# Moving the row norm, the routing and the slot scatter of a mixture of experts into the attention loop ahead of it

## The chip, the cores and the metric

The kernel runs on one core of one Trainium2 chip. Its engines are TensorE (PE), VectorE (DVE), ScalarE (ACT), GpSimd (POOL) and SyncE (SP), which work in parallel and wait for each other on semaphores; 16 DMA engines move data. The metric is the device time of one execution in microseconds. The kernel before takes 3004.46 us, the median of three runs (3000.68 to 3006.87).

## The reference

```python
x = x + tanh(g_xattn[0]) * L0_xattn(ctx, layernorm(x))   # perceiver attention, 8 heads of 128, keys: x rows and ctx rows
x = x + tanh(g_ffn[0])   * L0_ffn(layernorm(x))
x = x + tanh(g_xattn[1]) * L1_xattn(layernorm(x), ctx)   # strided attention, 16 heads of 16
x = x + tanh(g_ffn[1])   * L1_ffn(layernorm(x))          # softmax, best 2 of 8 experts, and a shared one

def L0_ffn(xf):                                   # xf: 3584 rows of 256
    scores = sigmoid(xf @ router_w.T)             # 64 experts
    sb  = scores + e_bias                         # in 8 groups of 8
    grp = top_k(sb.reshape(S, 8, 8), 2)[0].sum(-1)      # the two best of a group
    gmask = best 4 groups of grp
    topk_idx = top_k(where(gmask, sb, -inf), 8)[1]
    w = scores at topk_idx;  w = w / (w.sum(-1) + 1e-20)
    # each chosen expert: (silu(x @ gate) * (x @ up)) @ down, 128 wide; its rows gathered, sorted by expert
    routed = sum over the 8 of w * expert(x)
    shared = silu(xf @ sh_gate) * (xf @ sh_up) @ sh_down      # 512 wide
    return shared + routed
```

x is 32 batches of 112 rows of 256 numbers, ctx 32 batches of 375 rows. All is fp32.

## The kernel before

`build` calls four stages one after the other: `perceiver_attention` (152 to 1230 us and a start-up before it), `grouped_sigmoid_ffn` (to 2205 us), `strided_attention` and `softmax_top2_ffn`. The change touches the first two; the third only reads slot numbers and weights that they wrote. Products of fp32 precision are made from high and low fp32r parts, three products each, so most tensors have a `_hi` (made by ScalarE) and a `_lo` (made by VectorE or GpSimd).

**perceiver_attention** runs `attention_pipeline`: one step per batch, each engine with its own `step`. A step works on several batches at once: `s` is the current one, `t` the one before it, `f`, `g` and `e` those one, two and three ahead. The 896 rows of a batch (8 heads of 112 queries) are cut in R=7 tiles of 128 `r`, and all engines walk r = 0 to 6. Per tile TensorE makes `scores`, VectorE takes `row_max` (L582), ScalarE the exponential (`probs`, L477, with its sum in `rowsum`), VectorE the reciprocal and `norm_probs` (L588, L590), TensorE `turn`s the probabilities (L682) and ScalarE and VectorE take their high and low parts (L470, L595). Beside these the step holds, for batch `t`, the weighted rows (`px`), the output rows and the residual (`x_res`, L644, stored to `x1` by ScalarE), and for `f`, `g`, `e` the norms and turns of the next inputs. Steps alternate between even and odd batches: the odd one holds the query and key products of the next pair, so it is the longer one. A product tile of PSUM, `fill_ps`, has banks that these uses share in turn. The steps n=-3 to 1 and the last five are written out, those between are a hardware loop over pairs. SyncE loads the context, latents and residual rows, and in each step writes 1.4 MB of zeros into `xs` (`slots_in`), 46 MB in all.

**grouped_sigmoid_ffn** has three parts.
1. A block in which `norm_and_turn` (L817) loads all 28 tiles of 128 rows (`X`), makes the row norm `z` and its turned high and low parts `zT`, and the router's logits; then VectorE alone does the routing for all rows at once (L1975 to L2066): the sigmoid scores and bias, the best two of each group, the best four groups, the best eight experts (`chosen`), a running count over tiles, each row's rank in its expert (by bf16 products with a strictly upper matrix `before` and with ones), and the slot `first row of the expert + rank`. An expert's rows start at a multiple of 256, right behind the last expert's. The expert of each slot tile goes out to memory (`tile_experts`, L1929) and comes back as one row (`g_tile_expert`, L1931).
2. `dense_experts` (L962): four shared experts of 128, each over seven blocks of 512 rows. Per block TensorE makes gate, up and down products, ScalarE and VectorE the activation, the product `L_h` (L1124), its low part `L_h_lo` (L1054), and VectorE adds the result to `X` (L1109). Its helper hooks are used here: GpSimd does `write_slots` (L2113 to L2124), for each of the 28 tiles eight indirect DMAs that scatter `z` rows to their slots in `xs`, so `split_h` and `split_weights` go to VectorE (`pool_work`); VectorE does `slot_weights` (L2126) after its last block, three operations on 128x1792 numbers for each of the eight choices; SyncE stores slots and weights (`store_slots`, L2134).
3. `routed_experts` (L1666): 176 tiles of 256 slots. SyncE's `load` (L1726 to L1734) issues a tile's rows (256 KB, at a place known from the tile's number), reads the tile's expert into a register (`value_load`, L1733) and issues the expert's weights (384 KB) from there; `store` (L1736) writes the result to `ys` (`slots_out`). In the loop each pass of SyncE does `load(t)` and `store(t-6)`.

## Time and profile before

| | us |
|---|---|
| median of three runs | 3004.46 |
| profiled execution, its own time | 2998.6 |
| its span in the profile | 2996.9 |
| attention, first to last residual (with its start-up) | to 1229 |
| norm, turn, routing (first part of the grouped experts) | 1230 to 1353 |
| shared experts | 1353 to 1475 |
| scatters that outlast them | 1475 to 1668 |
| slot tiles | 1668 to 2205 |
| strided attention and last experts | 2205 to 2997 |

Over the span TensorE is busy 81% of the time, VectorE 60%, GpSimd 48% and ScalarE 39%. These shares are averages over stages with different limits; the rows below are cut by stage. Of the engines' names in rows, PEld is TensorE's loading of weights, SPq the DMA issues and register instructions of SyncE; `x` and a number count instructions, and what stands in brackets behind an instruction is the idle time before it and what ended it. PEclk is the clock that TensorE was granted, as a share of 2.4 GHz.

### The profile page before, as it was taken

What the parts mean: (1) busy time and instruction counts of PE and PEld (TensorE: products, weight loads), DVE (VectorE), ACT (ScalarE), POOL (GpSimd) and SP (SyncE); (2) the same over time, 40 slices, a digit from 0 to 9 for tenths busy, and PEclk for the clock granted to TensorE, in tenths of its full rate; (3) what the DMA queues carried; (4) which work ended last, traced back from release to release, by engine and by line L of the source; (5) the groups of instructions that cost most, each with busy time, mean ns of one, the idle gap of its engine ahead of it and who ended that gap; (6) DMA issues with size and microseconds to landing.
All of it is one profiled execution on the core that took longest, in us unless ns stands there. A gap on an engine that the chain in (4) does not pass through costs nothing. (4 is left out here: it accounts for less than half of the span.)

```text
span 2996.9 us, 51610 instructions
## 1 busy us (share of the span) xinstructions
PE 2436.3 (81%) x15726; PEld 2188.4 (73%) x15726; DVE 1812.2 (60%) x4175; ACT 1156.4 (39%) x2459; POOL 1433.2 (48%) x1351
## 2 busy tenths in 40 slices
PE   4799999999999999609600699999967888849999
PEld 4699999999998989508500588888866766628887
DVE  3677777777777776586830355555546666555555
ACT  2344444444444444203100466666642222223332
POOL 0323322332232222107877788888867777513333
PEclk8899999999999999859855799999988778769999
DMA  2211111112111120103225799999974444320001
GB/s 78 81 62 58 58 58 61 58 61 75 62 58 59 63 75 26 54 1 130 97 100 164 230 301 297 298 299 299 296 223 128 126 127 131 98 67 17 11 10 50
DMA packets 263759, 340.53 MB, mean 114 GB/s; under 512 B 41740, under 2 KB 214632, under 8 KB 263688
## 3 DMA queue, kind: packets, MB, share of 16 engines
q1 hardware_dynamic: 230850, 272.81, 29.2%
q0 software_dynamic: 23040, 58.75, 6.4%
q10 hardware_dynamic: 9798, 8.08, 0.9%
q8 instruction: 38, 0.62, 0.1%
q14 instruction: 33, 0.27, 0.0%
HBM read 199.22 MB, written 136.55 MB: 112 GB/s over the span
## 5 line engine op out<-in xcount | busy, mean ns | idle before, releaser
L1759 POOL TENSOR_TENSOR r_w_lo<-r_w_raw,r_w_hi 128x768 fp32r<-128x768 f32 x176 | 325.0, 1847 | 103.6 <-ACT r_w_hi L1778 102.4
L477 ACT ACTIVATE probs<-score_ps,nmax 128x487 f32<-128x487 f32 x224 | 149.7, 668 | 513.0 <-DVE nmax L582 513.0
L1796 DVE TENSOR_TENSOR r_xT_lo<-r_turn_ps,r_xT_hi 128x512 fp32r<-128x512 f32 x176 | 121.8, 692 | 323.5 <-ACT r_xT_hi L1773 323.5
L2118 POOL DMA_INDIRECT slots_in<-g_z_now,g_slot_now x224 | 241.7, 1079 | 157.7 <-DMA g_slot_now<-g_slot 89.7
L1426 POOL DMA_INDIRECT c_got<-slots_out,c_slot x256 | 251.6, 983 | 77.0 <-issue 68.1
L1818 PE MATMUL r_turn_ps<-g_ident,r_rows 128*128 128x128 f32 x704 | 107.1, 275 | 197.7 <-DMA r_rows<-slots_in 197.7
L1778 ACT ACTIVATE r_w_hi<-r_w_raw 128x768 fp32r<-128x768 f32 x176 | 148.6, 845 | 294.8 <-DMA r_w_raw<-in_L_ffn_packed 294.4
L1818 PEld LDWEIGHTS r_turn_ps<-g_ident,r_rows 128*128 128x128 f32 x704 | 82.0, 142 | 198.6 <-DMA r_rows<-slots_in 198.5
L74 PE MATMUL r_up_ps<-r_xT_hi,r_w_hi 128*128 128x256 f32 x704 | 200.6, 285 | 1.1 <-POOL r_w_lo L1759 1.1
L76 PE MATMUL r_up_ps<-r_xT_hi,r_w_lo 128*128 128x256 f32 x704 | 200.4, 285 | 0.0
L75 PE MATMUL r_up_ps<-r_xT_lo,r_w_hi 128*128 128x256 f32 x704 | 200.3, 285 | 0.0
L595 DVE TENSOR_TENSOR pT_lo<-turn_ps,pT_hi 125x512 fp32r<-125x512 f32 x224 | 153.1, 684 | 77.1 <-ACT pT_hi L470 77.1
L74 PE MATMUL fill_ps<-pT_hi,xn_hi 125*128 125x448 f32 (+1 forms) x512 | 189.1, 369 | 2.9 <-issue 2.5
L74 PE MATMUL score_ps<-xT_hi,qk_hi 128*128 128x488 f32 x448 | 190.8, 426 | 0.0
L76 PE MATMUL fill_ps<-pT_hi,xn_lo 125*128 125x448 f32 (+1 forms) x512 | 187.3, 366 | 0.0
L75 PE MATMUL fill_ps<-pT_lo,xn_hi 125*128 125x448 f32 (+1 forms) x512 | 186.9, 365 | 0.0
L1054 POOL TENSOR_TENSOR L_h_lo<-L_h,L_h_hi 128x512 fp32r<-128x512 f32 x70 | 90.7, 1296 | 191.4 <-ACT L_h_hi L1092 191.4
L76 PE MATMUL score_ps<-xT_hi,qk_lo 128*128 128x488 f32 x448 | 173.0, 386 | 0.0
L75 PE MATMUL score_ps<-xT_lo,qk_hi 128*128 128x488 f32 x448 | 172.4, 385 | 0.0
L590 DVE TENSOR_SCALAR probs<-probs,rinv 128x487 f32<-128x487 f32 x224 | 164.9, 736 | 8.0
L595 DVE TENSOR_TENSOR px_lo<-fill_ps,px_hi 128x448 fp32r<-128x448 f32 x128 | 79.5, 621 | 140.9 <-ACT px_hi L470 140.1
L453 POOL TENSOR_TENSOR xn_lo<-ln,xn_hi 112x256 fp32r<-112x256 f32 x32 | 23.6, 738 | 291.1 <-ACT xn_hi L470 291.1
(349 smaller groups left out, 8226.5 us busy)
## 6 DMA issues: line engine op xcount, KB each, us to landing
r_w_raw<-in_L_ffn_packed SPq DMA_DIRECT2D x176, 384.0 KB, 4.1
slots_in<-zeros SPq DMA_DIRECT2D x32, 1408.0 KB, 9.5
r_rows<-slots_in SPq DMA_DIRECT2D x176, 256.0 KB, 4.3
slots_out<-r_y SPq DMA_DIRECT2D x176, 256.0 KB, 4.3
ctx_raw<-in_ctx SPq DMA_DIRECT2D x32, 375.0 KB
c_cT<-in_ctx_T SPq DMA_DIRECT2D x32, 368.0 KB, 3.3
c_got<-slots_out,c_slot POOLq DMA_INDIRECT x256, 2.7
L_w_raw<-in_L_ffn_packed SPq DMA_DIRECT2D x10, 384.0 KB, 3.1
```

The costliest lines, as they stand in the source:

```text
L74: nc.tensor.matmul(out, lh, rh, start=start, stop=False)
L75: nc.tensor.matmul(out, lh, rl, start=False, stop=False)
L76: return nc.tensor.matmul(out, ll, rh, start=False, stop=stop)
L477: nc.scalar.activation(probs[n][:, :], score_ps[:, n, 0:KEYS], ACT.Exp, bias=nmax[:, n:n + 1], accum_out=rowsum[:, n:n + 1]).then_inc(exp_ ...
L590: nc.vector.tensor_scalar(probs[n][:, :], probs[n][:, :], rinv[:, n:n + 1], None, MUL).then_inc(probs_done, 1)
L595: nc.vector.tensor_tensor(dst[1], src, dst[0].bitcast(F32), SUB).then_inc(done, 1)
L1426: nc.gpsimd.indirect_dma_start(out=got[p][k][:, :], out_offset=None, in_=ys, in_offset=bass.IndirectOffsetOnAxis(ap=slot_now[p][:, k:k + 1 ...
L1759: nc.gpsimd.tensor_tensor(lo[:, :], buf(w_raw, d)[:, :], hi[:, :].bitcast(F32), SUB).then_inc(w_done, 1)
L1778: nc.scalar.activation(buf(w, d)[0][:, :], buf(w_raw, d)[:, :], ACT.Copy).then_inc(w_hi_done, 1)
L1796: nc.vector.tensor_tensor(lo[:, :], turn_ps[:, a.off % 2, :], hi[:, :].bitcast(F32), SUB).then_inc(x_done, 1)
L1818: last = nc.tensor.transpose(turn_ps[:, a.off % 2, n * SLOTS + s * 128:n * SLOTS + (s + 1) * 128], buf(rows, a)[:, s, n * 128:(n + 1) * 12 ...
L2118: nc.gpsimd.indirect_dma_start(out=xs, out_offset=bass.IndirectOffsetOnAxis(ap=slot_now[n][:, k:k + 1], axis=0), in_=z_now[n][:, :], in_of ...
```

## The change

It takes the first part of `grouped_sigmoid_ffn` and its scatters into the attention's steps.

- **Steps.** `step` now gets `near(k)`, the batch k away from the current one. Steps -3 to 9 are written out, and at the end five more steps follow (TAIL=6), in which the last batches' routing and scatters run.
- **Row norm,** for batch `u` (two behind): VectorE `row_stats` at r=2 and `row_shift` at r=4, GpSimd `row_rstd`, ScalarE `z` at r=6. SyncE stores `z` to memory (`z_rows`) and loads it back for the scatter (`z_now`).
- **Routing,** for pairs of batches. In even steps TensorE turns `z` (`rows_turn`, r=4), ScalarE copies `zT` (r=5), TensorE makes the logits in fp32 (`logits`, r=5), ScalarE takes exp(-logit). In the next odd step VectorE makes `choose`, 26 linked operations spread over r=0 to 5. In the next even one TensorE makes the ranks (`ranks`, r=0), and VectorE `place`s at r=1, 2, 4 and 6: rank plus next slot of the expert, slot numbers, and slot weights by eight weighted sums a batch. Each link waits for the one before it.
- **Scatter.** GpSimd issues the eight indirect DMAs of batch `v`, four at one place of its step and four at another. SyncE stores `zT`, slot numbers and weights.
- **Regions.** Each expert has its own region of 3584+256 rows in `xs`, so a row's place in `xs` is known before all rows are counted. The 46 MB of zeros are gone.
- **norm_probs** of tile r moves from the start of step part r+1 to the end of part r, behind the routing's operations.
- **grouped_sigmoid_ffn** now begins with a block that loads `zT`, `X`, the slot numbers and the counts, splits `zT` (ScalarE high, VectorE low), and makes from the counts, for each slot tile, its expert and its first row (`tile_place`, 2x256 numbers, out to memory and back). In the shared experts SyncE first writes 256 rows of zeros behind each expert's last row (`fill_tiles`, 64 DMAs with a register read each), VectorE turns the slot numbers from places in `xs` to places in `ys` in its first blocks (`move_slots`), SyncE stores them at the end (`finish_slots`), and GpSimd makes the low parts again.
- **Slot tiles.** `load` reads a second register, the tile's first row, ahead of the row load.

```diff
+    for n in range(-3, 10):
         known(n)
-    with eng.Fori(0, (nb - 6) // 2) as i:
-        for off in (2, 3):
-            step(off % 2, *(Batch(i, off + k) for k in (0, -1, 1, 2, 3)))
-    for n in range(nb - 4, nb + 1):
+    with eng.Fori(0, (nb - 4 - 10) // 2) as i:
+        for off in (10, 11):
...
+                    if odd and near(-5) is not None:
+                        pair = near(-5)
+                        wait_apart(sp, zT_done, pair.pair(1, 1), sp_passed)
+                        sp.dma_start(zT_rows[:, :, bass.ds(pair.count(Q), Q2)], zT[:, :, :]).then_inc(zT_stored, 16)
+                    if odd and v is not None:
+                        wait_apart(sp, route, v.pair(LINKS, LINKS), sp_passed)
...
+                            for dst, src in ((slots_out, slot), (weights_out, slot_weight)):
+                                sp.dma_start(dst[at(v, 2), :, :].rearrange("a q k -> q a k"), src[:, :, :]).then_inc(slots_stored, 16)
+                    if w is not None:
+                        p = w.parity
+                        if not w.first(2):
+                            wait_apart(sp, sent[p], w.uses() * TOP, sp_passed)
+                        wait_apart(sp, z_stored[p], w.uses(1), sp_passed)
+                        sp.dma_start(z_now[p][:, :], z_rows[at(w), :, :].rearrange("a q d -> q (a d)")).then_inc(z_back[p], 16)
+                    if u is not None:
+                        wait_apart(sp, z_done, u.count(1, 1), sp_passed)
+                        sp.dma_start(z_rows[at(u), :, :].rearrange("a q d -> q (a d)"), z[:, u.parity, :]).then_inc(z_stored[u.parity], 16)
...
-                        share = zeroed.shape[0] // NB
-                        sp.dma_start(zeroed.rearrange("(b k p) d -> b p k d", b=NB, p=128)[at(s), :, :, :].rearrange("a p k d -> p (a k) d"),
-                                     zeros[:, :].unsqueeze(1).broadcast_to([128, share // 128, D])).then_inc(zeros_out, 16)
...
+                def scatter(v, start, stop):
+                    p = v.parity
+                    if start == 0:
+                        wait_apart(pool, route, v.pair(LINKS, NUMBERED), pool_passed)
+                        wait_apart(pool, z_back[p], v.uses(1), pool_passed)
+                    for k in range(start, stop):
+                        nc.gpsimd.indirect_dma_start(out=xs, out_offset=bass.IndirectOffsetOnAxis(ap=slot[:, p, k:k + 1], axis=0),
+                                                     in_=z_now[p][:, :], in_offset=None).then_inc(sent[p], 16)
...
+                        if r == 5 and turned is not None:
+                            act.wait_ge(zT_mm, turned.pair(1, 1))
...
+                            nc.scalar.activation(zT[:, :, :], zT_ps, ACT.Copy).then_inc(zT_done, 1)
+                        if r == 6 and u is not None:
+                            act.wait_ge(f_shift_done, u.count(1, 1))
...
+                            nc.scalar.activation(z[:, u.parity, :], x_res[u.parity][:, :], ACT.Identity, bias=f_shift[:, 0:1],
+                                                 scale=f_rstd[:, 0:1]).then_inc(z_done, 1)
...
+                        if r == 6 and turned is not None:
+                            act.wait_ge(logits_mm, turned.pair(1, 1))
...
+                            nc.scalar.activation(odds[:, :, :], logit_ps, ACT.Exp, scale=-1.0).then_inc(odds_done, 1)
...
+                def choose(pair, r, links):
+
+                    if r == 0:
+                        dve.wait_ge(odds_done, pair.pair(1, 1))
+                        if not pair.first(2):
+                            links.after()
+                        links.done(V.tensor_scalar(score[:, :, :], odds[:, :, :], 1.0, None, ADD))
+                        links.after()
+                        links.done(V.reciprocal(score[:, :, :], score[:, :, :]))
...
+                        links.after(dve_passed)
+                        for b in range(2):
+                            last = V.max(best[:, b, :], top1[:, b, :])
+                        links.done(last)
...
+                def place(pair, r, links):
+
+                    if r == 1:
+                        dve.wait_ge(rank_mm, pair.pair(1, 1))
+                        if pair.first(2):
+                            dve.wait_ge(regions_ok, 1)
+                        links.done(V.tensor_tensor(rank[:, :, :], ahead_ps, both(next_slot), ADD))
+                        links.after()
+                        links.done(V.tensor_tensor(next_slot[:, :], next_slot[:, :], here_ps, ADD))
+                        assert links.n == COUNTED
...
+                        if not pair.first(2):
+                            dve.wait_ge(slots_stored, pair.pair(32))
+                            for p in range(2):
+                                dve.wait_ge(sent[p], pair.uses() * TOP)
+                        links.done(V.tensor_scalar(slot[:, :, :], best[:, :, :], -1.0, None, ADD))
...
+                        for k in range(TOP):
+                            last = V.scalar_tensor_tensor(out=unused[k], in0=rank[:, b, :], scalar=best[:, b, k:k + 1], in1=score[:, b, :],
+                                                          op0=ALU.is_equal, op1=MUL, accum_out=slot_weight[:, b, k:k + 1])
...
-                            norm_probs(t, R - 1)
-                        if r >= 1 and s is not None:
-                            norm_probs(s, r - 1)
                         if s is not None:
                             row_max(s, r)
+                        if chooses is not None:
+                            choose(chooses, r, links)
+                        if places is not None:
+                            place(places, r, links)
...
+                        if s is not None:
+                            inverse(s, r)
+                            norm_probs(s, r)
...
+                def ranks(pair, s):
+
+                    pe.wait_ge(route, pair.pair(LINKS, CHOSEN))
+                    if s is not None:
+                        pe.wait_ge(qk_done, s.pair(QK8, 7))
+                    nc.tensor.matmul(ahead_ps[:, 0, :], before[:, :], chosen[:, 0, :], start=True, stop=True)
+                    nc.tensor.matmul(ahead_ps[:, 1, :], before[:, :], chosen[:, 1, :], start=True, stop=False)
+                    nc.tensor.matmul(ahead_ps[:, 1, :], every[:, :], chosen[:, 0, :], start=False, stop=True)
+                    for b in range(2):
+                        last = nc.tensor.matmul(here_ps, every[:, :], chosen[:, b, :], start=b == 0, stop=b == 1)
...
+                    for c in range(CC):
+                        for b in range(2):
+                            last = nc.tensor.transpose(zT_ps[:, c, b * Q:(b + 1) * Q], z[:, b, c * 128:(c + 1) * 128], ident[0:Q, 0:Q])
...
+                    for b in range(2):
+                        for c in range(CC):
+                            last = nc.tensor.matmul(logit_ps[:, b, :], zT[:, c, b * Q:(b + 1) * Q], router[:, c, :], start=c == 0, stop=c == CC - 1)
...
-                sp.dma_start(buf(rows, t)[:, :, :], xs_v[bass.ds(t.count(1), 1), :, :, :].rearrange("a p s d -> p (a s) d")
+                first = sp.value_load(tile_place[0:1, 1, bass.ds(t.count(1), 1)], min_val=0, max_val=xs.shape[0] - SLOTS)
+                sp.dma_start(buf(rows, t)[:, :, :], xs[bass.ds(first, SLOTS), :].rearrange("(s p) d -> p s d", p=128)
...
-                expert = sp.value_load(tile_expert[0:1, bass.ds(t.count(1), 1)], min_val=0, max_val=packed.shape[0] - 1)
+                expert = sp.value_load(tile_place[0:1, 0, bass.ds(t.count(1), 1)], min_val=0, max_val=packed.shape[0] - 1)
...
+                    for b in range(NBLK):
+                        sp.dma_start(zT_raw[:, :, cols(b)], zT_rows[:, :, cols(b)]).then_inc(raw_in[b], 16)
...
+                        sp.dma_start(slot[:, :, :], slots_made.rearrange("(t p) k -> p t k", p=128)).then_inc(x_in_sem, 16)
+                    sp.dma_start(X[:, :, :], x_in.rearrange("(t p) d -> p t d", p=128)).then_inc(x_in_sem, 16)
...
+                        sp.dma_start(places.rearrange("a j p -> p a j"), place_i[:, :, :]).then_inc(places_out, 16)
...
+                    for b in range(NBLK):
+                        act.wait_ge(raw_in[b], 16)
+                        nc.scalar.activation(zT[0][:, :, cols(b)], zT_raw[:, :, cols(b)], ACT.Copy).then_inc(hi_done, 1)
...
+            def fill_tiles(sp):
+                for e in range(NR):
+                    end = sp.value_load(ends[0:1, e:e + 1], min_val=0, max_val=NR * REGION - SLOTS)
+                    sp.dma_start(xs[bass.ds(end, SLOTS), :].rearrange("(s p) d -> p s d", p=128),
+                                 zeros[:, :].unsqueeze(1).broadcast_to([128, SLOTS // 128, D])).then_inc(filled, 16)
...
+                if n < TOP:
+                    chain.link(nc.vector.tensor_tensor(hit[:, :, :], slot_f[:, :, n:n + 1].broadcast_to(EACH_ROW),
+                                                       regions[:, :].unsqueeze(1).broadcast_to(EACH_ROW), ALU.is_ge))
+                    chain.link(nc.vector.tensor_tensor(hit[:, :, :], hit[:, :, :], less[:, :].unsqueeze(1).broadcast_to(EACH_ROW), MUL))
+                    chain.link(nc.vector.tensor_reduce(moved[:, :, n:n + 1].rearrange("p t a -> p (t a)"), hit[:, :, :], AX.X, ADD))
```

## Rows read from the trace of the kernel before

**Rows 1.** Windows by stage: start:end, us, busy us and count per engine, PEclk, DMA, GB/s

```profile
152.00:1208.00 1056.00, 1036.80 (x6713) 958.80 (x6712) 750.57 (x1730) 477.35 (x1119) 305.85 (x289) 1.00 0.18 59
1230.00:1353.00 123.00, 26.61 (x136) 16.39 (x136) 95.57 (x368) 17.62 (x30) 10.51 (x21) 0.64 0.13 42
1353.00:1475.00 122.00, 120.57 (x672) 105.10 (x672) 84.23 (x172) 36.78 (x60) 94.09 (x90) 0.99 0.35 116
1475.00:1668.00 193.00, 0.00 (x0) 0.00 (x0) 49.53 (x27) 0.00 (x0) 147.65 (x134) 0.51 0.38 121
1668.00:2205.00 537.00, 488.75 (x3796) 454.17 (x3797) 292.50 (x516) 353.59 (x692) 439.07 (x345) 0.99 0.97 296
```

**Rows 2.** Timeline at three edges: start, us, engine, line, operation, operands

```profile
1228.77 0.48 DVE L644 SCALAR_TENSOR_TENSOR x_res<-fill_ps,gate_a,x_res 112x256 f32<-112x256 f32 x1 [4.48 <-PE fill_ps L76]
...
1347.15 0.83 SPq L1028 DMA_DIRECT2D L_w_raw<-in_L_ffn_shared  x2
...
1667.82 0.38 SPq L1729 DMA_DIRECT2D r_rows<-slots_in  x1
```

**Rows 3.** Windows of one odd and one even batch of the attention loop

```profile
622.95:662.23 39.28, 39.11 (x269) 36.63 (x269) 28.78 (x74) 18.60 (x45) 10.05 (x11) 1.00 0.18 58
662.23:690.50 28.27, 27.20 (x169) 24.84 (x168) 19.70 (x42) 11.85 (x27) 10.99 (x9) 1.00 0.21 69
```

**Rows 4.** Register read of L1733 (ns min/median/max, starts), and SyncE's timeline at 1671 us

```profile
L1733 SPq TENSOR_LOAD <-g_tile_expert x176: 268/828/1143, 1668.2 to 2202.6; - x176
...
1671.28 0.44 SPq L1729 DMA_DIRECT2D r_rows<-slots_in  x1
1672.47 0.36 SPq L1734 DMA_DIRECT2D r_w_raw<-in_L_ffn_packed  x1
1672.87 0.43 SPq L1729 DMA_DIRECT2D r_rows<-slots_in  x1
```

**Rows 5.** GpSimd's scatter L2118: one in the timeline, and landing of all 224

```profile
1590.17 0.96 POOL L2118 DMA_INDIRECT slots_in<-g_z_now,g_slot_now  x1 [0.30 <-issue]
...
DMA to landing us min/median/max: 2.4/2.4/6.7
```

**Rows 6.** Window while 28 row tiles load, and SyncE's wait for the places

```profile
1240.00:1244.00 4.00, 0.09 (x1) 0.12 (x2) 3.90 (x18) 0.20 (x1) 2.61 (x4) 0.50 1.07 358
...
SPq L1931 <- DMA tile_experts<-g_expert_i: 9.8, 1, 9.8
```

**Rows 7.** Timelines of VectorE (three) and GpSimd (the last experts' stage)

```profile
1478.02 2.03 DVE L2131 TENSOR_TENSOR g_hit<-g_hit,g_score 128x1792 f32<-128x1792 f32 x1
...
1411.17 0.69 DVE L1124 TENSOR_TENSOR L_h<-L_gated,L_up_ps 128x512 f32<-128x512 f32 x1 [0.59 <-issue]
...
1413.17 1.65 DVE L1109 SCALAR_TENSOR_TENSOR g_X<-L_down_ps,L_weight,g_X 128x256 f32<-128x256 f32 x4
...
2806.12 1.30 POOL L1054 TENSOR_TENSOR L_h_lo<-L_h,L_h_hi 128x512 fp32r<-128x512 f32 x1 [2.94 <-ACT L_h_hi L1092]
```

**Rows 8.** VectorE's timeline in the routing, and one reciprocal of the loop

```profile
1333.81 0.29 DVE L2051 TENSOR_TENSOR g_passed<-g_upto,g_tile_no 128x128 f32<-128x128 f32 x1
...
1326.13 0.33 DVE L2030 RECIPROCAL g_total<-g_total 128x28 f32<-128x28 f32 x1
...
603.51 0.15 DVE L588 RECIPROCAL rinv<-rowsum 128x1 f32<-128x1 f32 x1
...
1339.33 3.65 DVE L2064 MAX8 g_best<-g_work 128x8 f32<-128x64 f32 x28
```

**Rows 9.** VectorE's timeline in the strided attention: statistics of 112 rows

```profile
2500.26 0.43 DVE L1518 BATCH_NORM_STATS2 c_stats<-c_x_in 112x6 f32<-112x256 f32 x1
```

**Rows 10.** TensorE's timeline in the strided attention: fp32 transposes and products

```profile
2503.11 0.41 PE L1631 MATMUL c_ps<-c_ident,c_z 112*128 112x112 f32 x2 [0.84 <-ACT c_z L1472]
...
2501.14 1.14 PE L1588 MATMUL c_ps<-c_w,c_cT 128*92 128x64 f32 x12
```

**Rows 11.** The normalisation of probabilities by source line: ns min/median/max

```profile
L590 DVE TENSOR_SCALAR probs<-probs,rinv x224: 472/474/3027, 103.7 to 1214.2; 128x487 f32<-128x487 f32 x112
```

634 lines of the change are left out of this document (363 added, 271 removed).

## The prediction

> **What bounds the kernel now.** I read the stages first: busy times of each engine in windows that I cut where the chain of work changes hands [rows 1]. In the attention loop TensorE is busy 1036.8 of 1056 us at clock 1.00, VectorE 71%, GpSimd 29%: TensorE bounds it. From 1230 to 1353 (norm, turn, routing) TensorE has 26.6 us of work and VectorE 95.6. From 1353 to 1475 the shared experts run, TensorE bound. From 1475 to 1668 TensorE does nothing: GpSimd alone issues slot scatters. From 1668 to 2205 the 176 slot tiles run with the DMA engines at 0.97. Then the edges of the stretch that the change rebuilds [rows 2]: the attention's last addition ends at 1229.3, the shared experts' first weights are issued at 1347.2, the first slot rows at 1667.8. So 438.6 us lie between the attention's end and the slot tiles.
>
> Next one pair of batches of the loop [rows 3]: 39.3 us for the odd batch and 28.3 for the even one. VectorE has 28.8 and 19.7 us of work in them, so 10.5 and 8.6 us of room.
>
> Last SyncE in the slot tiles [rows 4]. The register read of the tile's expert (L1733) starts 176 times between 1668.2 and 2202.6: one tile per 3.05 us, the quicker first ones among them. It takes 0.27 us at the least, as at the stage's start, and 0.83 us in the median. SyncE has next to no waits in that stage, so its instructions fill the 3.05 us, and 0.56 us of them is a read that waits for something, most likely for the DMAs issued just before. DMA engines and SyncE are both close to the bound; either can set the pitch.
>
> **The change, part by part.** All is summed against the profiled execution: span 2996.9, own time 2998.6, which is 5.9 below the median of 3004.5.
>
> *What goes.* The 438.6 us stretch. Its 224 scatters on GpSimd cost 0.96 + 0.30 us each [rows 5], 283 us, of which 193 lie bare behind the experts.
>
> *What stands in its place,* in order of time from the last addition:
> - Drain of five more pipeline steps. GpSimd sets it. The scatters of batches 27 to 31 are 40 of 1.26 us, 50.4 us [rows 5]. They begin about 6 us late, because the last row norm (steps r=0 to 2 of the routing of pair 28 stand ahead of it on VectorE) is queued before them on GpSimd. In between, the slot numbers of batch 30 overwrite those of 29, so VectorE waits for the landing, 2.4 us and half a us more, and at the end the last one lands, 2.4. With 1 us of ending: 63 us. VectorE's own work of those steps, two routings, is some 30 us and lies beside it.
> - The second block. It loads zT and X, 7.3 MB, at 358 GB/s [rows 6]: 21 us, and with starting up and changing block 26. The table of places is written behind these loads on the same queue. The old one, 256 numbers of 4 bytes, took 9.8 us to land [rows 6]; the new one has 512, so between 10 (if the time is fixed) and 20: I take 18, since its packets are the only work there. Reading it back 3. The table's arithmetic (some 20 small operations, 10 us) and the seven splits of zT hide under the loads. 47 us, or 38 to 52.
> - To the first product: from the weights' issue at 1347.2 to 1353, 6 us [rows 1, 2], and one more because GpSimd makes the low part (its 128x512 takes 1.30 against VectorE's 0.69 [rows 7]). 7 us.
> - The shared experts. 28 blocks took 122 us [rows 1], 4.36 each. Now VectorE moves the slots in the first eight blocks: three operations of 2.03 + 0.03 us, with 0.69 for h and 1.65 for the addition [rows 7]: 8.5 us per block, so 68 instead of 35, and 5 us to the first h. SyncE meanwhile issues 64 fills with a register read each. A read with its arithmetic and one DMA issue took 1.19 us at the stage's start [rows 4], so 77 us; expert 2's weights stand behind them, and ScalarE waits for these in expert 1's third block, which is reached at about 75 us. These two delays lie on each other. 73 + 19 blocks of 4.36 = 155 us. If the fills take their full writing time at a poor rate instead, 110 us, it is 190.
> - Last stores: X, then the slot numbers, then the change of block: 14 us.
>
> Sum 63 + 47 + 7 + 155 + 14 = 286, against 438.6: **153 us less** (110 to 175).
>
> *The attention loop* is where it is paid back. Per pair VectorE gets in the odd batch the choice of experts. In it 128x128 costs 0.29 us; a reciprocal 0.15 for 1 number and 0.33 for 28, hence 6.5 ns a number and 0.97 for 128; a maximum of 64 0.13 [rows 8]. With 0.035 us for each link: 1.6, 1.6, 1.1, 0.6, 1.7 and 1.6 us in r=0 to 5, 8.2 us, another 0.7 where a second semaphore is counted. Row statistics and shift: 0.43 us [rows 9] + 0.16 + 0.15 + 0.16 = 0.9 for each batch. So the odd batch goes from 28.8 to 38.6 of 39.3 us. The even one gets the places (two of 0.29, one 0.2, maxima 0.33, 16 weighted sums of 0.16 to 0.2: 4.3) and goes from 19.7 to 25 of 28.3. TensorE gets its work in the even batch alone: two transposes took 0.41 us, twelve fp32 products of 64 columns 1.14 [rows 10]. Four transposes 0.7, four products 0.8 with their own start, five bf16 products 0.4: 1.9 us, straight on the bound. The routing is written between the row maximum and the first wait for ScalarE, so it falls into idle time. That the normalisation moves to the end of the same step takes away TensorE's waits for probs; it is idle for 19.2 us in the whole loop [rows 1], so this is under 1.3 us a pair. At 98% VectorE will not hide all: I take 2 us in the odd batch and 2 in the even one, 4 us in 14 pairs: **56 us more**. The bounds are 2 us a pair (28, TensorE's work alone) and 9 (126, below). Queued behind VectorE's new waits are the row maximum and the low parts that TensorE's banks wait for. GpSimd gets 20 us more a pair on 21 of 68: it stays beside. SyncE, past which z, zT and slot numbers are moved, has seven more transfers a pair and waits there for ScalarE's z, ahead of the next context load, which has a batch to spare. The 46 MB of zeros that go were not on the path.
>
> *The slot tiles.* Each tile has one more register read, ahead of its row load. Unblocked it adds 0.78 us (1.19 us between the two issues that hold a read, 0.41 between two that hold none [rows 4]). The steady read has 0.56 us of waiting in it. If that waiting shrinks by as much as the new read brings, 0.22 us a tile is left; if not, 0.78. Neither is shown. I take 0.43, near the middle, as the new read stands behind the store and will wait for a part of it: 172 tiles, **74 us more** (38 to 134).
>
> The Trainium skill bears on this term ("DMA: Bandwidth & Descriptors", Latency and other measured facts): it gives a floor of about 600 ns for a tensor_load. The trace disagrees, with 270 ns at the least. By the page's figure the term would be an estimated 0.33 us higher a tile than the unblocked one, 190 us, and the whole 93 us slower; I don't use it.
>
> Sum: -153 + 56 + 74 = -23. Own time 2975.6; at the level of the median **2981 us**.
>
> **The rivals.**
> - *All of it hides.* SyncE's waiting shrinks fully (38) and the loop pays TensorE's work alone (28): -87, 2917. For it: the DMA share of 0.97, which says the engines and not SyncE set the pitch. Against: SyncE has next to no wait in its loop. Chance 0.22.
> - *SyncE becomes the slot tiles' bound,* on the other side: every read waits for the DMAs in front of it, and 0.78 us a tile stays. -153 + 56 + 134 = +37, 3041. It decides from a pitch of 3.05 + 97/172 = 3.61 us. For it: the read takes its 0.27 us only while few transfers are under way. Chance 0.17.
> - *The fills hold up expert 2:* +40, 3021. Chance 0.07.
> - The forecast: 0.37.
>
> **How the numbers follow.** A measurement of this kernel tells 0.2%, 6 us, from no change. The forecast's own range is 2945 to 3015. Faster: all of the first rival, 0.31 of the forecast's 0.37, 0.04 of the others: 0.57. Same 0.06. Slower 0.37. The range takes in the first rival's centre and both slow ones': 2900 to 3070.
>
> **What would show it.** The pair's length in the loop, 71.5 us against 67.6, and VectorE's idle time in odd batches; 63 us from the last addition to the block's end with GpSimd scattering throughout; the pitch of L1733's successor, 3.5 us; the shared experts at 155 us with blocks of 8.5 us at first. Wrong if the pitch stays below 3.3 or passes 3.61, if a pair takes over 73 us, or if the clock, 0.99 in the slot tiles [rows 1], falls there because TensorE pauses longer.

## The result, and the profile after

The changed kernel takes 2952.39 us (median of four runs, 2951.26 to 2959.23), the kernel before 3005.66 (four runs): a ratio of 0.9828, 95% interval 0.9807 to 0.9850. That is 53 us less where 23.5 less was forecast. The direction was right and the time lies in the range, but the gain is more than twice the forecast one.

The profiled execution of the changed kernel has a span of 2957.2 and took 2959.2 us, 6.8 above its kernel's median, while that of before (span 2996.9, time 2998.6) lay 7.1 below the median of its four runs. So the profiles differ by 39.7 us and the medians by 53.3: 14 of the 30 us that the forecast missed lie in which executions were profiled, and in no stage. Between the two profiles the stages compare like this (edges as in [rows 2]: the last addition of the attention, the issue of the shared experts' first weights, their first product and last addition, the first and the last issue of slot rows):

| stage, us | before | after | forecast |
|---|---|---|---|
| to the attention's last addition | 1229.3 | 1284.1 (+54.8) | +56 |
| drain of the pipeline | | 66.4 | 63 |
| second block | | 38.0 | 47 |
| to the first product | | 5.9 | 7 |
| shared experts | | 164.1 | 155 |
| last stores | | 8.1 | 14 |
| sum of these five | 438.6 | 282.5 (-156.1) | 286 (-153) |
| slot tiles, first to last row load | 534.3 | 596.9 (+62.6) | +74 |
| the rest | 794.8 | 793.7 (-1.1) | 0 |

No term is off by more than 12 us, but together they are 17 us on the same side (11 in the slot tiles, 3 in the five stages, 1 in the loop, 1 in the rest), and the net was a small difference of large numbers: -153 + 56 + 74.

Windows by stage of the changed kernel, with the columns of [rows 1]: the loop, the drain, the second block, the shared experts' first eight blocks, their other twenty, the slot tiles.

```profile
152.00:1260.00 1108.00, 1060.28 (x6937) 976.18 (x6937) 934.61 (x2782) 494.31 (x1180) 532.19 (x552) 1.00 0.17 49
1284.00:1350.50 66.50, 4.41 (x26) 3.50 (x24) 24.84 (x148) 1.70 (x4) 42.45 (x46) 0.52 0.32 95
1350.50:1388.50 38.00, 0.00 (x0) 0.00 (x0) 15.90 (x39) 7.60 (x8) 0.85 (x5) 0.50 0.64 197
1394.00:1474.00 80.00, 54.20 (x216) 43.83 (x216) 73.20 (x64) 10.61 (x19) 22.73 (x10) 0.82 0.61 213
1474.00:1558.50 84.50, 79.59 (x456) 69.18 (x456) 48.02 (x105) 25.07 (x41) 29.42 (x22) 1.00 0.11 38
1566.60:2166.00 599.40, 500.78 (x3801) 455.86 (x3802) 293.08 (x516) 353.71 (x692) 438.36 (x346) 0.99 0.89 265
```

Against [rows 1]: VectorE in the loop is now busy 84% of the time, GpSimd 48% in place of 29%; the 193 us without TensorE are gone, though the drain and the second block hold only 4.4 us of its work in 105; and in the slot tiles the DMA share fell from 0.97 to 0.89.

*The loop.* An odd and an even batch, from first exponential to first exponential, of the kernel before and of the changed one:

```profile
623.64:663.00 39.36, 39.19 (x270) 36.71 (x269) 28.86 (x73) 18.60 (x45) 10.05 (x11) 1.00 0.18 58
663.00:693.99 30.99, 29.92 (x182) 27.25 (x181) 21.52 (x46) 13.39 (x31) 10.99 (x9) 1.00 0.21 67
```

```profile
645.81:689.07 43.26, 40.75 (x279) 37.64 (x278) 37.92 (x110) 18.87 (x46) 19.05 (x21) 1.00 0.18 51
689.07:720.32 31.25, 30.23 (x190) 27.64 (x189) 26.33 (x87) 14.17 (x33) 19.49 (x19) 1.00 0.19 57
```

A pair went from 70.35 to 74.51 us, +4.2 (the even batch of [rows 3] was cut 2.7 us short, so the 67.6 of the prediction was no pair, and its 71.5 and its limit of 73 us hang on that). TensorE's busy time rose by 1.87 us, its idle time from 1.24 to 3.53. VectorE got 9.1 us of work in the odd batch and 4.8 in the even one. TensorE's waits in the pair, odd batch first:

```profile
PE turn_ps L953 <- DVE probs L718: 1.3, 1, 1.3
PE fill_ps L74 <- issue: 0.7, 1, 0.7
PE fill_ps L1059 <- DVE qk_lo L733: 0.5, 1, 0.5
...
PE fill_ps L74 <- ACT e_odds L656: 1.0, 1, 1.0
```

The first of them starts with a pair of VectorE instructions that is held up. VectorE and GpSimd at that moment:

```profile
673.32 2.95 DVE L701 TENSOR_SCALAR x_lat<-x_lat,lat_mv,lat_rstd 112x256 f32<-112x256 f32 x2
...
673.45 0.87 POOL L552 TENSOR_TENSOR xn_lo<-ln,xn_hi 112x256 fp32r<-112x256 f32 x1 [1.36 <-ACT xn_hi L575]
674.28 1.83 POOL L560 TENSOR_TENSOR xn_lo<-xn,xn_hi 125x768 fp32r<-125x768 f32 x1
```

The two instructions of L701 take 0.73 us together elsewhere in the same batch (683.39). Here they end when GpSimd's two are over, 2.2 us late.

This is not new with the change. In the kernel before, the normalisation of one tile in every even batch took 2.96 us in place of 0.47 in the same way, and one in every odd batch 1.57:

```profile
683.63 2.96 DVE L590 TENSOR_SCALAR probs<-probs,rinv 128x487 f32<-128x487 f32 x1
...
683.22 1.29 POOL L459 TENSOR_TENSOR ln<-x_lat,bl 112x512 f32<-112x512 f32 x1
684.47 1.85 POOL L461 TENSOR_TENSOR xn_lo<-xn,xn_hi 125x768 fp32r<-125x768 f32 x1
```

Summed over a pair, the time by which VectorE's instructions exceed their usual length is 3.6 us before and 5.3 in the changed kernel.

*Shared experts.* The same shows between VectorE's slot operations and GpSimd's low parts:

```profile
1417.84 2.02 DVE L2317 TENSOR_TENSOR g_hit<-g_slot_f,g_regions 128x1792 f32<-128x1792 f32 x1
1419.90 2.97 DVE L2319 TENSOR_TENSOR g_hit<-g_hit,g_less 128x1792 f32<-128x1792 f32 x1
1422.90 2.02 DVE L2320 TENSOR_REDUCE g_moved<-g_hit 128x28 f32<-128x1792 f32 x1
...
1418.66 2.32 POOL L1370 TENSOR_TENSOR L_h_lo<-L_h,L_h_hi 128x512 fp32r<-128x512 f32 x1 [6.97 <-ACT L_h_hi L1408]
1420.94 3.61 POOL L1365 TENSOR_TENSOR L_w_lo<-L_w_raw,L_w_hi 128x768 fp32r<-128x768 f32 x1
```

L2319 takes 2.97 where L2317 of the same size takes 2.02, and GpSimd's low part 2.32 where it took 1.30 [rows 7]. A block takes 9.3 us, not 8.5.

*Slot tiles.* The two register reads of a tile (ns min/median/max), the first row ahead of the row load and the expert behind it, and SyncE's issues over one tile:

```profile
L2050 SPq TENSOR_LOAD <-g_tile_place x176: 265/273/1138, 1565.9 to 2162.8; - x176
...
L2055 SPq TENSOR_LOAD <-g_tile_place x176: 264/306/687, 1567.1 to 2164.0; - x176
```

```profile
1902.33 0.40 SPq L2060 DMA_DIRECT2D slots_out<-r_y  x1
1903.64 0.37 SPq L2051 DMA_DIRECT2D r_rows<-slots_in  x1
1904.85 0.35 SPq L2056 DMA_DIRECT2D r_w_raw<-in_L_ffn_packed  x1
1905.44 0.40 SPq L2060 DMA_DIRECT2D slots_out<-r_y  x1
```

The read that took 0.83 us [rows 4] takes 0.31, though nothing was done to it, and the new one 0.27. SyncE waits for no semaphore here, so its instructions fill the tile's 3.11 us; the mean of 175 tiles is 3.41. The two reads together take 0.79 us in the mean of all tiles, no more than the one of before, 0.78.

### The profile page after: what moved, and what is told of

Read it like the earlier page. It is cut to its first block and busy times, and to the rows that moved or that the text cites. A ratio compares the mean times of both kernels' runs of the same rounds, so it can differ in the third digit from the quotient of the medians.

```text
span 2957.2 us, 54408 instructions
## 1 busy us (share of the span) xinstructions
PE 2470.2 (84%) x15863; PEld 2208.8 (75%) x15863; DVE 1935.1 (65%) x5065; ACT 1166.6 (39%) x2504; POOL 1513.4 (51%) x1466
## 5 line engine op out<-in xcount | busy, mean ns | idle before, releaser
L1370 POOL TENSOR_TENSOR L_h_lo<-L_h,L_h_hi 128x512 fp32r<-128x512 f32 x98 | 135.4, 1382 | 301.1 <-ACT L_h_hi L1408 301.1
L524 POOL DMA_INDIRECT slots_in<-z_now,e_slot x256 | 245.9, 961 | 76.1 <-issue 70.4
L2118 DVE TENSOR_TENSOR r_xT_lo<-r_turn_ps,r_xT_hi 128x512 fp32r<-128x512 f32 x176 | 121.7, 691 | 188.5 <-ACT r_xT_hi L2095 188.5
L74 PE MATMUL r_down_ps<-r_w_hi,r_h_hi 128*128 128x256 f32 x352 | 117.1, 333 | 72.7 <-POOL r_h_lo L2085 70.0
L718 DVE TENSOR_SCALAR probs<-probs,rinv 128x487 f32<-128x487 f32 x224 | 155.1, 692 | 7.9
L2128 DVE TENSOR_TENSOR r_h<-r_gated,r_up_ps 128x256 f32<-128x256 f32 x176 | 74.0, 421 | 129.8 <-ACT r_gated L2105 129.2
L953 PE MATMUL turn_ps<-ident_a,probs 128*125 128x128 f32 x896 | 138.2, 277 | 23.1 <-DVE probs L718 23.1
L1425 DVE SCALAR_TENSOR_TENSOR X<-L_down_ps,L_weight,X 128x256 f32<-128x256 f32 x280 | 116.1, 476 | 51.9 <-PE L_down_ps L76 51.9
```

What stands on the lines that cost most here:

```text
L74: nc.tensor.matmul(out, lh, rh, start=start, stop=False)
L524: nc.gpsimd.indirect_dma_start(out=xs, out_offset=bass.IndirectOffsetOnAxis(ap=slot[:, p, k:k + 1], axis=0), in_=z_now[p][:, :], in_offset ...
L718: nc.vector.tensor_scalar(probs[n][:, :], probs[n][:, :], rinv[:, n:n + 1], None, MUL).then_inc(probs_done, 1)
L953: last = nc.tensor.transpose(turn_ps[0:MP, n, k * 128:(k + 1) * 128], probs[n][:, kc_col[k]:kc_col[k] + MP], ident[:, :])
L1370: eng.tensor_tensor(h[n][1][:, :], h32[n][:, :], h[n][0][:, :].bitcast(F32), SUB).then_inc(h_done, 1)
```

## The experiments

Each kernel here ran once, but for the last two with four runs each; pitches and pairs are read from the traces. The kernel before, run beside them, took 2999 to 3009 us, with a median of 3002.1 in the last seven runs.

**Who sets the slot tiles' pitch.** Four kernels. First the changed kernel with ScalarE issuing the result stores.

```diff
@@ routed_experts, sync
-                    store(Step(i, off - 6))
@@ routed_experts, scalar, end of step
+                if c is not None:
+                    act.wait_ge(y_done, c.count(1, 1))
+                    act.dma_start(ys_v[bass.ds(c.count(1), 1), :, :, :]..., buf(y, c)[:, :, :]).then_inc(buf(y_out, c), 16)
```

> The changed kernel with the result stores of the slot tiles issued by ScalarE at the end of its step in place of SyncE. In the changed kernel a tile takes 3.41 us. Theory (SyncE's own instructions set the pitch, since its register reads no longer wait): SyncE loses a store of about 0.6 us a tile, its sum falls to about 2.8 us, and the pitch falls to 3.0 to 3.1 us, where the DMA engines bound it as in the kernel before; its reads wait again; the whole is about 60 us shorter. Rival (the rows' new places in memory, or the register reads, slow the transfers): the pitch stays at 3.3 us or more.

2885.1 us; pitch 3.00. SyncE had set the 3.41, as the theory had it. Its second half, that the DMA engines then bound the kernel, is not borne out: over 470 us ScalarE waits 1.9 us for weights in all. Its own steps, with the stores among them, fill the tile: the stores come every 2.96 us, 3.23 us behind a branch of the loop. One more thing showed: the reads stand at other distances from the stores now, and the second is held again.

```profile
L2055 SPq TENSOR_LOAD <-g_tile_place x176: 263/653/1177, 1560.6 to 2085.4; - x176
```

Then one read a tile:

```diff
-                first = sp.value_load(tile_place[0:1, 1, ...])
-                sp.dma_start(buf(rows, t)[:, :, :], xs[bass.ds(first, SLOTS), :]...
+                expert = sp.value_load(tile_place[0:1, 0, ...])
+                sp.dma_start(buf(rows, t)[:, :, :], xs.rearrange("(e r) d -> e r d", e=64)[bass.ds(expert, 1), 0:SLOTS, :]...
...
-                expert = sp.value_load(tile_place[0:1, 0, ...])
```

> The changed kernel with one register read a tile: the tile's rows are taken from the start of its expert's region, so the read of the expert, now ahead of the row load, serves both loads. Left out: later tiles of an expert read its first 256 rows, so the routed part of the result is another. Theory (SyncE's own instructions): pitch 3.05 us, and the read takes 0.8 us again in the median. Rival (regions spread over memory make the row loads slower): the pitch stays near 3.4 us.

2854.6 us; pitch 2.83, below the 3.05 of the kernel before, and the read takes 0.27 us in the median, not 0.8. The rival falls. The theory had the cause right, SyncE's own instructions, but neither number: the old pitch was no floor, and the read isn't held.

The kernel before with a read more:

```diff
                              ).then_inc(buf(rows_in, t), 16)
+                sp.value_load(tile_expert[0:1, bass.ds(t.count(1, 5), 1)], min_val=0, max_val=packed.shape[0] - 1)
```

> The kernel before with a second register read a tile, whose value isn't used, behind the row load. Nothing else of the change is in it. Theory (SyncE's own instructions): pitch 3.3 to 3.45 us in place of 3.05, the whole 45 to 65 us longer, and the median read falls from 0.83 to about 0.3 us. Rival (what the changed kernel lost there comes from the regions): the read hides in the waiting of the other and the pitch stays within 0.05 us of 3.05.

3097.2 us; pitch 3.63, +0.58 a tile, more than expected. The first of two reads that follow each other is held, the second isn't:

```profile
L1731 SPq TENSOR_LOAD <-g_tile_expert x176: 268/737/1170, 1666.0 to 2301.1; - x176
...
L1734 SPq TENSOR_LOAD <-g_tile_expert x176: 261/266/562, 1666.9 to 2302.5; - x176
```

So the read's waiting isn't a reserve that another read can use up. It depends on when the read comes. In the kernel before the read starts about 1.2 us behind the issue of a result store, and is held until 2.0 us behind it: the store at 1807.79, the weights at 1810.18, with 0.43 us of register instructions ahead of them.

```profile
1807.79 0.40 SPq L1738 DMA_DIRECT2D slots_out<-r_y  x1
1808.44 0.37 SPq L1729 DMA_DIRECT2D r_rows<-slots_in  x1
1810.18 0.35 SPq L1734 DMA_DIRECT2D r_w_raw<-in_L_ffn_packed  x1
```

In the changed kernel the first read stands right behind the store and is through 0.9 us after its issue, and the second comes 1.8 us after it, when the hold is about over. That the row load, and not the store, holds the read is ruled out there: the second read comes right behind a row load and takes 0.31 us, while the first, where it starts 1.0 us behind the store with no load between them, takes 0.93. The last kernel of this group tests that on the kernel before, with nothing added:

```diff
+                expert = sp.value_load(tile_expert[0:1, bass.ds(t.count(1), 1)], ...)
                 sp.dma_start(buf(rows, t)[:, :, :], xs_v[...
...
-                expert = sp.value_load(tile_expert[0:1, bass.ds(t.count(1), 1)], ...)
```

> The kernel before with the register read of the tile's expert moved ahead of the tile's row load, so that it stands right behind the store and not 1.2 us behind its issue. Nothing is added or left out. Theory (a register read that falls between about 0.9 and 2.0 us behind the issue of a result store is held until 2.0 us; outside of that it takes 0.27 us): the read's median falls from 0.83 to 0.27 us and the pitch from 3.05 to 2.8 to 2.9 us, some 30 to 40 us in all. Rival (the DMA engines, busy 0.97 of the time, set the pitch of the kernel before and the read waits only as long as there is time): pitch 3.05 us.

2963.0 us against 3002.1 of the kernel before; pitch 2.84.

```profile
L1729 SPq TENSOR_LOAD <-g_tile_expert x176: 263/271/1071, 1667.9 to 2164.4; - x176
...
1700.00:2150.00 450.00, 425.24 (x3466) 409.98 (x3465) 262.16 (x474) 318.48 (x630) 398.17 (x316) 1.00 0.97 321
```

The theory holds: the DMA share is 0.97 as before, and yet the tiles come faster, at 321 GB/s in place of 298 in the same 450 us of the kernel before. SyncE is no longer the only bound: it waits 25 us of the 450 for results to store, where it waited for nothing before. The long reads, up to 1.07 us, are the first of each pass of the hardware loop: one pass in four tiles brings a branch, after which the read comes later and into the hold (in the changed kernel the store at 1911.63 is followed by the rows only at 1914.11).

**The shared experts.** The changed kernel with its slot operations one to a block:

```diff
+                n, part = divmod(n, 3)
-                if n < TOP:
+                if n < TOP and part == 0:
...
+                if n < TOP and part == 1:
...
+                if n < TOP and part == 2:
```

> The changed kernel with one of the 25 slot operations behind each of the first 25 blocks of the shared experts in place of three behind each of the first eight. Theory (VectorE's and GpSimd's exclusion and VectorE's load make the first eight blocks 9.3 us long and the rest 4.2): VectorE then has about 4.4 us of work a block, and the 28 blocks take 120 to 135 us in place of 162. The second operation's 2.97 us falls to about 2.0 only if GpSimd's low part doesn't meet it. Rival (the 64 fills on SyncE hold expert 2's weights): the stage stays at 140 us or more, with a gap in TensorE's work ahead of expert 2.

The stage took 155.0 us: the rival. Blocks took 4.2 us in the median, but TensorE stood once for 26.1 us ahead of expert 2, whose weights SyncE issued behind 64 fills:

```profile
PE L_down_ps L74 <- POOL L_h_lo L1370: 28.9, 3, 26.1
...
ACT L_w_hi L1394 <- DMA L_w_raw<-in_L_ffn_shared: 27.3, 1, 27.3
```

Then the fills in two halves as well:

```diff
-                if sp_early and e.first(2) and e.off == 1:
-                    sp_early(sp)
+                if sp_early and isinstance(e.i, int) and e.off in (1, 2):
+                    sp_early(sp, e.off - 1)
...
-                for e in range(NR):
+                for e in range(half * NR // 2, (half + 1) * NR // 2):
```

> The changed kernel with the slot operations spread over 25 blocks, as in the run before it with that alone, and the 64 fills in two halves, one behind the issue of expert 1's weights and one behind expert 2's. With the spread alone the stage took 155 us in place of 164, with one gap of 26.1 us in TensorE's work ahead of expert 2, whose weights stood behind the 64 fills. Theory (the two costs lay on each other; with both gone TensorE bounds the blocks): 28 blocks of 4.3 to 4.4 us, first product to last addition 124 to 131 us, no gap over 2 us. Rival (the fills' transfers themselves hold the weights): a gap of 10 us or more stays.

126.8 us, 2911.7 in all. Both costs were there and lay on each other: spreading the slot operations alone brought 9 us, both edits together 37. The fills alone were not split; in the changed kernel TensorE waits nowhere for expert 2, so that edit by itself should bring about nothing, but no run shows it.

```profile
1389.40:1516.20 126.80, 121.87 (x672) 103.72 (x672) 112.02 (x169) 36.63 (x59) 59.62 (x31) 0.98 0.46 159
```

**The loop.** Without VectorE's routing operations:

```diff
-                        links.done(V.tensor_scalar(score[:, :, :], odds[:, :, :], 1.0, None, ADD))
+                        links.n += 1
+                        dve.sem_inc(route, 1)
... (all links alike, but one that steps fixed slot numbers)
```

> The changed kernel whose loop does no routing on VectorE: the 33 links of a pair are counted without their operations, but for one that steps fixed slot numbers (448 rows for each expert); row norm, TensorE's turn, logits and ranks, ScalarE's and GpSimd's work and all DMAs stay. Left out: scores, choice, ranks and slot weights, so the routed result is another. The changed kernel takes 74.53 us a pair (43.27 and 31.24), the kernel before 70.34. Theory (4.19 us a pair are 1.9 of TensorE's own work and 2.3 of TensorE waiting for VectorE, which is late by its routing operations): 72.0 to 72.6 us a pair, the odd batch at 40.5 or less. Rival (GpSimd's scatters and row norm, or the waits by which engines hand rows on, cost it): 73.5 us or more a pair.

72.27 us a pair, as the theory had it: 2.26 us of the 4.2 are VectorE's routing. The other 1.9 are 1.4 us of TensorE's busy time and 0.5 of its idle time; the remaining 0.5 us of the 1.87 by which TensorE's busy time had grown goes with the routing, though its instructions stay.

```profile
633.91:675.36 41.45, 40.70 (x281) 38.01 (x280) 30.41 (x76) 19.01 (x47) 18.78 (x21) 1.00 0.19 56
675.36:706.18 30.82, 29.79 (x188) 27.22 (x187) 21.37 (x50) 14.53 (x34) 19.26 (x19) 1.00 0.18 55
```

With the routing at the end of each part:

```diff
                         if s is not None:
                             row_max(s, r)
-                        if chooses is not None:
-                            choose(chooses, r, links)
-                        if places is not None:
-                            place(places, r, links)
...
                             pT_lo(s, r - 1)
+                        if chooses is not None:
+                            choose(chooses, r, links)
+                        if places is not None:
+                            place(places, r, links)
```

> The changed kernel with the routing operations of each part r of the loop written behind the low part of the probabilities, at the end of the part, in place of right behind the row maximum. Same work on every engine. Theory (the routing delays what TensorE waits for only where it stands ahead of it): TensorE's gaps of 0.75 and 1.02 us ahead of the first weighted rows shrink, the pair takes 73.3 to 74.2 us. Rival (VectorE is short of time in total, so its order is indifferent): 74.4 to 74.8 us. Other rival (the next row maximum comes later and delays ScalarE's exponentials): over 75 us.

3138.1 us, 88.4 a pair: the third case, and far beyond it. The row maximum of the next tile stands behind the routing, ScalarE's exponentials behind that, and ScalarE's copy of `zT` behind those. TensorE waits 4.9 us for it in the even batch, and the mean granted clock of that batch is 0.91 (half speed, 1.2 GHz, for 6.8 us of it):

```profile
PE fill_ps L1083 <- ACT zT L640: 4.9, 1, 4.9
...
763.36:803.05 39.69, 33.72 (x195) 30.47 (x194) 28.08 (x87) 14.16 (x34) 19.29 (x19) 0.91 0.16 46
```

So the place right behind the row maximum is worth 14 us a pair.

With GpSimd's low parts behind all eight scatters in odd batches:

```diff
-                        scatter(v, 0, 4)
+                        scatter(v, 0, TOP if odd else 4)
...
-                    if v is not None:
+                    if v is not None and not odd:
                         scatter(v, 4, TOP)
```

> The changed kernel with all eight scatters of an odd batch ahead of GpSimd's two low parts of the context (xn_lo), in place of four ahead and four behind; the even batch as it was. Theory (a GpSimd operation on two SBUF tiles and a VectorE TENSOR_SCALAR on SBUF exclude each other: the latents' norm took 2.95 us for two of 0.36 while xn_lo ran, and TensorE then stood 1.29 us): xn_lo moves some 4 us later, the two of the latents' norm take 0.8 us together, TensorE's gap of 1.29 us goes, and the odd batch falls from 43.27 to 42.0 to 42.6, unless xn_lo meets a normalisation of the probabilities there. Rival (no exclusion, VectorE was only late): the latents' norm keeps its 2.95 us and the odd batch stays at 43.2.

L701 took its 0.73 us and TensorE's wait of 1.3 us for `probs` went. But the odd batch took 43.4, not 42: the low parts now met the next VectorE instruction with two SBUF inputs, of 128 columns, which took 2.67 us in place of 0.28, and TensorE waited later, for `qk_lo`.

```profile
669.79 0.73 DVE L701 TENSOR_SCALAR x_lat<-x_lat,lat_mv,lat_rstd 112x256 f32<-112x256 f32 x2
...
673.61 2.67 DVE L825 TENSOR_TENSOR e_score<-e_score,e_chosen 112x128 f32<-112x128 f32 x1
...
673.57 0.75 POOL L552 TENSOR_TENSOR xn_lo<-ln,xn_hi 112x256 fp32r<-112x256 f32 x1
674.28 1.84 POOL L560 TENSOR_TENSOR xn_lo<-xn,xn_hi 125x768 fp32r<-125x768 f32 x1
```

The exclusion is shown, and moving GpSimd's work here only chose whom it holds up: VectorE loses 2.2 us in one place or 2.4 in the other. Last, the normalisation at its old place:

```diff
+                        if r >= 1 and s is not None:
+                            inverse(s, r - 1)
+                            norm_probs(s, r - 1)
                         if s is not None:
                             row_max(s, r)
...
-                        if s is not None:
-                            inverse(s, r)
-                            norm_probs(s, r)
```

> The changed kernel with the reciprocal and the normalisation of the probabilities back at the start of the next part of the step, as in the kernel before. The prediction put the gain of the new place at under 1.3 us a pair. Theory (TensorE turns the probabilities of a tile a part later, so the place matters only where VectorE is late, and then it helps): 74.6 to 76.5 us a pair against 74.53. Rival (the old place is better, since the row maximum is what ScalarE and TensorE wait for first): under 74.4 us.

2992.5 us, 77.5 a pair: 2.95 more than the changed kernel, beyond the range of the theory. The loss is in the even batch (34 to 35 us in place of 31.2), where ScalarE's `zT` comes 1.8 us late for TensorE, and the mean granted clock is 0.95:

```profile
PE fill_ps L1086 <- ACT zT L640: 1.8, 1, 1.8
...
708.69:742.60 33.91, 31.90 (x189) 28.86 (x188) 26.98 (x87) 14.28 (x34) 19.04 (x19) 0.95 0.17 52
```

**Put together.** Regions of 4096 rows, so that one read gives both numbers, with the two edits of the shared experts; the loop as it was:

```diff
-    return rows + SLOTS
+    assert rows + SLOTS <= 4096
+    return 4096
...
-                expert = sp.value_load(tile_place[0:1, 0, ...])
-                sp.dma_start(buf(w_raw, t)[:, :], packed[bass.ds(expert, 1), :, :]...
+                sp.dma_start(buf(w_raw, t)[:, :], packed[bass.ds((first >> 12).with_bounds(min_val=0, max_val=63), 1), :, :]...
```

> A version meant to be faster than both: the changed kernel with regions of 4096 rows, so that a tile's expert is its first row shifted right by 12 and one register read a tile serves both loads; with the slot operations spread over 25 blocks of the shared experts and the fills in two halves. The loop is as it was. Theory (SyncE's own instructions set the tile's pitch; the read right behind the store isn't held up): pitch 2.83 to 2.95 us against 3.41, some 80 to 100 us, and the shared experts 127 us against 164: about 2820 to 2840 us in all. Rival (the 2.83 us of the run with one read came from reading the same rows again): pitch 3.0 to 3.1 us, 2850 to 2870 us.

2824.08 us, ratio 0.9403 (0.9387 to 0.9419) to the kernel before: 178 us less, and 128 less than the changed kernel. Pitch 2.86 with real places, so the 2.83 above owed little to rows read twice. What sets the 2.86 was not tested: TensorE is busy 94% of that window, and SyncE waits 19 us of 380 for results.

```profile
1600.00:1980.00 380.00, 358.75 (x2925) 346.11 (x2924) 220.78 (x400) 268.67 (x533) 336.27 (x266) 1.00 0.98 320
```

The same with ScalarE issuing the result stores, by the edit of the first experiment:

> The same version with the result stores issued by ScalarE as well. Theory: SyncE has then some 0.6 us less a tile and isn't the bound; TensorE has about 2.6 us of work a tile, and the pitch is set by the DMA engines or the chain over four buffers: 2.7 to 2.9 us. Rival (the stores' reading of SBUF now meets the register read at any moment and ScalarE comes later by its issue, 0.4 us): 2.95 us or more, no faster than the version without it.

2845.99 us, ratio 0.9478 (0.9462 to 0.9494), pitch 2.98: the rival's time, but only one of its two reasons. The read's median does rise from 0.27 to 0.42 us, since it now starts 1.5 to 2.2 us behind a store. But SyncE is not the bound here and has time for that:

```profile
SPq L2056 <- POOL r_w_lo L2074: 109.6, 125, 1.3
```

That is a wait of 0.9 us a tile in a window of 380 us (1600 to 1980). ScalarE waits for no transfer in it, where it waited 37 us for weights in the version before, and its stores come every 2.96 us, 3.23 behind a branch, as in the first experiment. So it is ScalarE's steps, made longer by the issue of the store, that most likely set the pitch of both.

## Why the prediction came out as it did

The direction came out as forecast, and the first two of the three terms within 3 us. The step that failed is the third, the slot tiles' term: it was put at 74 us and measured 62.6, which is 11 of the 17 us of the miss that lie in stages.

- *What bounds the kernel now.* Wrong for the slot tiles, in the doubt that it left. DMA engines "at 0.97" bound nothing: the run with the read moved ahead had 0.97 as well and a pitch of 2.84. SyncE set 3.05. "Most likely for the DMAs issued just before" was half right: the read is held behind the store, not behind the row load.
- *The stretch ahead of the slot tiles.* -156 against -153. The drain goes as described, scatters of 0.94 + 0.30 us throughout, with two waits of 2.8 us for slot numbers. SyncE waited 13.4 us for the places, not 18. The shared experts needed 164 for 155: up to the ninth block's `h` 78.6 us for 73, since the exclusion of GpSimd and VectorE adds 0.95 us to each of eight blocks, and 85.5 for 83 behind it. That slot operations and fills "lie on each other" is borne out by the two runs of the shared experts.
- *The loop.* +54.8 against +56, 4.2 us a pair against 4, and TensorE's own 1.9 against 1.87 measured, 1.4 without the routing. The split of 2 and 2 was wrong (the odd batch got 3.9 and the even one 0.3). That VectorE is late because GpSimd holds it up was named only in a rival. A pair takes 74.5 us, past the 73 that the prediction set itself as a sign of being wrong; but that limit was counted from 67.6, and from the true 70.35 the forecast of 4 us gives 74.35. The total hides two larger terms, though. Routing and row norm without the moved normalisation cost 7.1 us a pair; the move gives 2.95 back. "Under 1.3 us a pair" was a bound from the kernel before, where TensorE had no more idle time to give back; in the changed kernel it has.
- *The slot tiles.* +62.6 us for +74, 0.36 us a tile for 0.43. The reason given for taking the middle, "as the new read stands behind the store and will wait for a part of it", fails in three tiles of four: right behind the store the read takes 0.27 us. In the fourth it stands behind the branch of SyncE's loop and takes 0.94. Between two stores lie 4.30 us across a branch and 3.17 otherwise (means of 148 tiles), against 3.0 to 3.2 in the kernel before, branch or not, since the read there ends about 2.0 us behind the store in either case. So 0.3 of the 0.36 us comes from the one tile in four with a branch, which the prediction did not have, and the other three gained 0.09 us, less than its lower bound of 0.22.
- *The forecast's size.* The other 14 us of the miss are in the two profiled executions, and why they differ so from their medians is open. A net forecast of 23 us, made of -153, 56 and 74, could not fix its own size; its own range, 2945 to 3015, held the time.
- *The rivals.* That all hides in the slot tiles didn't happen, nor that 0.78 us stay. The exclusion of VectorE and GpSimd is real and dearer for one event than was priced (2.2 us against 0.65), but the events are few: all that the routing adds on VectorE, this included, is 2.3 us a pair, and the pair stayed below the 5.6 us from which that rival decides. "No row here shows such a pair" is true of instructions with two SBUF inputs only: the 3.03 us of [rows 11], a normalisation, are the same hold, and the kernel before has one in every batch of its loop, which the prediction could have priced. The fills did not hold up expert 2: its weights were issued at 1463.7, behind the last fill, and TensorE, later still by the slot operations, waited nowhere for them. The clock in the slot tiles stayed at 0.99.

The Trainium skill ("SBUF — State Buffer", Who interferes with whom) says that a VectorE instruction with two SBUF inputs, or one like `tensor_scalar` in a two-port mode, and GpSimd's reading exclude each other, whole instructions at a time, and that `tensor_reduce` is free of it. The traces agree: a `tensor_tensor` took 2.67 for 0.28 us and a `tensor_scalar` pair 2.95 for 0.73, though which mode that pair ran in no trace shows; and L2320, a `tensor_reduce`, kept its 2.02 us at 1422.90 while GpSimd's L1365 was running (1420.94 to 1424.55).

## What to carry to other kernels

Where a queue's instructions fill a loop, look at where each register read stands, not only at how many there are: moving one read ahead of a load gave 39 us here, as much as the whole change showed between its two profiles. A busy share of 0.97 of the DMA engines is no proof that they bound: with the same share of 0.97 over 450 us they moved 100739 packets in the kernel before and 108366 with the read moved, 69 and 65 ns each in the mean. Two costs that lie on each other can be worth little one by one and much together (9 us for one of them, 37 us for both), and an edit's worth depends on what else is late: the moved normalisation, at most 1.3 us a pair in the kernel before, was worth 2.95 in the changed one.

## What the runs showed of the hardware

- A register read from SBUF on SyncE takes 0.27 us, but up to 1.1 if it starts between about 0.9 and 2.0 us behind the issue of a 256 KB store from SBUF. Stores that ScalarE issues hold it as well: with them, reads that started up to 0.7 us behind the store took 0.27 us in the median, and those that started 1.1 to 1.5 us behind it 0.84. Why was not tested; that the store's own reading of SBUF is in its way is only argued.
- Short waits of TensorE in a loop where it is otherwise busy can cost its clock, but not each does. With the normalisation at its old place, a wait of 1.8 us in the even batch was followed in nine of ten batches by 3.4 us at half speed (1.2 GHz), and a wait of 1.7 us in the odd batch in two of ten. A wait of 4.9 us went with 6.8 us at half speed. The changed kernel, with waits of up to 1.3 us, kept 1.00.
- GpSimd's 128x512 low part took 2.32 us beside VectorE instructions with two SBUF inputs and 1.30 without them; a VectorE instruction of 128 columns took 2.67 us in place of 0.28.
